# Projection, attention and gated FFN on eight cores: two gate/up units placed before the projection, and row tiles 4 to 15 turned by DMA

## The edit

- Before the projection, TensorE computes the gate/up units of blocks 0 and 1 for the first 512 rows (64 matmuls, `first_gate`, `first_up`), with their own weight buffers; the units that stand later move up by two, and 106 instead of 108 come after the product with W.
- Row tiles 4 to 15 are turned by `dma_start_transpose` on SyncE's queue, from `xn_t` into `xnT_lo` or `xnT_t`; TensorE's matmuls with the identity and ScalarE's copies for them are gone.
- The first four row tiles have a place of their own each, and tile 0 is loaded in two halves. The copies of the turned tiles 0, 1 and 3 are VectorE's, that of tile 2 ScalarE's, and the turned groups use all eight PSUM banks.
- ScalarE runs one small Ln before the first statistics come in.
- The rows of head 0 are scaled by VectorE inside the loop over the units (behind the sums of unit 62), not behind it, and the first gate/up unit in head 0 uses other PSUM banks and waits for other semaphores.
- GpSimd's first loads wait for the third row tile instead of the second, and begin with the two weight blocks.

```diff
     x_t = [sb(f"x_t{i}", [128, 2048], F32, o)
-           for i, o in enumerate((160 * KB, 168 * KB, 192 * KB))]
+           for i, o in enumerate((160 * KB, 168 * KB, 192 * KB, 32 * KB))]
...
-        def turned_behind(i):
-            if 12 <= i < 56:
-                return ((4 + (i - 12) // 4, (i - 12) % 4),)
-            if i in (56, 57):
-                return ((15, 2 * (i - 56)), (15, 2 * (i - 56) + 1))
-            return ()
+        def x_place(tb):
+            return tb if tb < 4 else tb % 2
+        def x_landed(tb):
+            return 16 if tb < 4 else 16 * ((tb - 4) // 2 + 2)
+        def last_unit(tb):
+            return max(i for i, (tile, q) in enumerate(UNITS) if tile == tb)
+        def turn_bank(tb, grp):
+            return (2 + 4 * (tb % 2) + grp) % 8
...
+        def U(e):
+            return (1, 3)[e] if e < 2 else e + 2
+        LATE = EARLY + 2
...
-                if 4 * tb + grp >= 2:
-                    t.wait_ge(sem["xnT_set"], 4 * tb + grp - 1)
-                bank = 6 + grp % 2
+                if tb >= 2:
+                    t.wait_ge(sem["xnT_set"], 4 * (tb - 2) + grp + 1)
+                ofs = 512 * turn_bank(tb, grp)
                 for kk in range(4):
                     k = grp * 4 + kk
                     mm = t.matmul(
-                        PS[:, bank * 512 + kk * 128: bank * 512 + (kk + 1) * 128],
+                        PS[:, ofs + kk * 128:ofs + (kk + 1) * 128],
                         xn_t[tb % 2][:, 128 * k:128 * (k + 1)], ident[:, :],
                         start=True, stop=True)
                 mm.then_inc(sem["xn_turned"], 1)
@@ -228,8 +257,21 @@
             for tb in range(4):
                 for grp in range(4):
                     turn_xn(tb, grp)
+            t.wait_ge(sem["xnT_set"], 12)
+            t.wait_ge(sem["xnT_copied"], 4)
+            for b in range(2):
+                t.wait_ge(sem[f"first_in{b}"], 16)
+                for up in range(2):
+                    ofs = 512 * ((6 + 2 * b + up) % 8)
+                    for k in range(16):
+                        mm = t.matmul(PS[:, ofs:ofs + 512], wgu_first[b][:, up, k, :],
+                                      xnT_lo[:, k, 0:512], start=(k == 0), stop=(k == 15))
+                    mm.then_inc(sem["first_up" if up else "first_gate"], 1)
             for i, (tb, q) in enumerate(UNITS):
-                t.wait_ge(sem["xnT_set"], 4 * tb + 4)
+                if tb >= 4:
+                    t.wait_ge(xT_ld[tb % 2], 16 * ((tb - 4) // 2 + 1))
+                if i in (4, 5):
+                    t.wait_ge(sem["first_fused"], 2)
                 if i >= 6:
                     t.wait_ge(sem["rn_set"], i - 5)
                 pofs = unit_bank(i)
@@ -242,8 +284,6 @@
                                   whT[:, k, 512 * q:512 * (q + 1)],
                                   start=(k == 0), stop=(k == 15))
                 mm.then_inc(sem["w_done"], 1)
-                for tile, grp in turned_behind(i):
-                    turn_xn(tile, grp)
...
-                    if u == 0:
+                    if e == 0:
+                        t.wait_ge(sem["first_fused"], 2)
+                    elif e == 1:
                         t.wait_ge(sem["rn_set"], 64)
-                    elif u == 1:
-                        t.wait_ge(sem["xnT_set"], 64)
-                    elif u <= 16:
-                        t.wait_ge(sem["cs_copied"], u - 1)
-                    elif u == 19:
+                    elif e == 2:
+                        t.wait_ge(sem["early_gated"], 2)
...
-                    if h == 0 and s == 17:
-                        t.wait_ge(sem["rn_set"], 64)
...
-            for u in range(EARLY, 128):
+            for u in range(LATE, 128):
                 blk, half = divmod(u, 2)
-                pg = (u % 4) * 1024
+                pg = late_bank(u)
...
             def stats(tb):
-                v.wait_ge(x_ld[tb % 3], 16 * (tb // 3 + 1))
                 for c in range(4):
+                    if c == 0:
+                        v.wait_ge(x_ld[x_place(tb)], x_landed(tb))
+                    elif tb == 0 and c == 2:
+                        v.wait_ge(sem["x_in4"], 16)
                     v.bn_stats(ln_part[tb % 2][:, c, :],
-                               x_t[tb % 3][:, 512 * c:512 * (c + 1)]).then_inc(sem["ln_part"], 1)
+                               x_t[x_place(tb)][:, 512 * c:512 * (c + 1)]).then_inc(sem["ln_part"], 1)
...
+            def copy_xnT(tb, grp):
+                ofs = 512 * turn_bank(tb, grp)
+                v.wait_ge(sem["xn_turned"], 4 * tb + grp + 1)
+                v.tensor_copy(xnT_lo[:, 4 * grp:4 * (grp + 1), 128 * tb:128 * (tb + 1)],
+                              PS[:, ofs:ofs + 512]).then_inc(sem["xnT_set"], 1)
...
+            def first_gate(b):
+                ofs = 512 * ((6 + 2 * b) % 8)
+                v.wait_ge(sem["first_tanh"], b + 1)
+                if b:
+                    v.wait_ge(sem["first_fused"], b)
+                v.scalar_tensor_tensor(
+                    w_sq[1][:, :], w_sq[0][:, :], 1.0, PS[:, ofs:ofs + 512],
+                    ALU.add, ALU.mult).then_inc(sem["first_gated"], 1)
+            def first_product(b):
+                ofs = 512 * ((7 + 2 * b) % 8)
+                v.wait_ge(sem["first_gated"], b + 1)
+                v.wait_ge(sem["first_up"], b + 1)
+                v.scalar_tensor_tensor(
+                    fuse_at(b)[:, 0:512], PS[:, ofs:ofs + 512],
+                    hgu[:, b:b + 1], w_sq[1][:, :],
+                    ALU.mult, ALU.mult).then_inc(sem["first_fused"], 1)
...
             for tb in range(4):
                 stats(tb)
+            for tb in (0, 1):
+                for grp in range(4):
+                    copy_xnT(tb, grp)
+            for grp in range(4):
+                copy_xnT(3, grp)
             gains()
-            for i in range(64):
-                sums(i)
-                if i >= 1:
-                    norm(i - 1)
-                if i % 4 == 3 and 7 <= i < 55:
-                    stats((i - 7) // 4 + 4)
+            for b in range(2):
+                first_gate(b)
+                first_product(b)
...
-            turned_and_scaled(0)
+            for i in range(64):
+                sums(i)
+                if i >= 1:
+                    norm(i - 1)
+                if i % 4 == 3 and 7 <= i < 55:
+                    stats((i - 7) // 4 + 4)
+                if i == 62:
+                    turned_and_scaled(0)
             norm(63)
...
+            s.activation(rsv[0][:, 4:5], eps[:, 0:1], AF.Ln, bias=0.0, scale=1.0)
...
-                if tb >= 2:
+                if 2 <= tb < 6:
                     s.wait_ge(sem["xn_turned"], 4 * (tb - 1))
-                s.activation(xn_t[tb % 2][:, :], x_t[tb % 3][:, :], AF.Identity,
+                elif tb >= 6:
+                    s.wait_ge(xT_ld[tb % 2], 16 * ((tb - 6) // 2 + 1))
+                s.activation(xn_t[tb % 2][:, :], x_t[x_place(tb)][:, :], AF.Identity,
                              bias=sc[:, 1:2], scale=sc[:, 0:1]).then_inc(sem["xn_set"], 1)
...
             for tb in range(4):
                 normalize(tb)
-                for grp in range(4):
-                    copy_xnT(tb, grp)
...
+            for grp in range(4):
+                copy_xnT(2, grp)
+            s.wait_ge(sem["gq_set"], 4)
+            for b in range(2):
+                ofs = 512 * ((6 + 2 * b) % 8)
+                s.wait_ge(sem["first_gate"], b + 1)
+                if b:
+                    s.wait_ge(sem["first_gated"], b)
+                s.activation(w_sq[0][:, :], PS[:, ofs:ofs + 512], AF.Tanh, bias=0.0,
+                             scale=hsg[:, b:b + 1]).then_inc(sem["first_tanh"], 1)
...
-                for tile, grp in turned_behind(i):
-                    copy_xnT(tile, grp)
...
-            for tb in range(NTB):
-                if tb >= 3:
-                    y.wait_ge(sem["xn_set"], tb - 2)
-                if 4 <= tb < 7:
-                    y.wait_ge(wt_ld[(4, 6, 7)[tb - 4]], 16)
-                y.dma_start(out=x_t[tb % 3][:, :],
-                            in_=x_in[128 * tb:128 * (tb + 1), :]).then_inc(x_ld[tb % 3], 16)
+            def load_x(tb):
+                y.dma_start(out=x_t[x_place(tb)][:, :],
+                            in_=x_in[128 * tb:128 * (tb + 1), :]).then_inc(x_ld[x_place(tb)], 16)
+            y.dma_start(out=x_t[0][:, 0:1024], in_=x_in[0:128, 0:1024]).then_inc(x_ld[0], 16)
+            y.dma_start(out=x_t[0][:, 1024:2048],
+                        in_=x_in[0:128, 1024:2048]).then_inc(sem["x_in4"], 16)
+            for tb in range(1, 4):
+                load_x(tb)
+            y.wait_ge(sem["xn_set"], 2)
+            for tb in (4, 5):
+                y.wait_ge(wt_ld[(4, 6)[tb - 4]], 16)
+                load_x(tb)
+            for tb in range(4, NTB):
+                y.wait_ge(sem["xn_set"], tb + 1)
+                if tb >= 10:
+                    y.wait_ge(sem["w_done"], last_unit(tb - 2) + 1)
```

(158 more changed lines are left out.)

8 lines of the change are left out of this document (3 added, 5 removed).

## What the kernel has to compute

```python
xn = layernorm(x)                                  # x: (4, 2048, 2048) f32
# attention with one weight W (2048 x 2048), 16 heads of 128
w = (xn @ W.T)                                     # split into heads
q, k, v = rms_norm(w, g1), rms_norm(w, g2), rms_norm(w, g3)
att = q @ k.T / sqrt(128)
score = softmax(att, axis=-1) + softmax(att, axis=-2)
s = (score @ v) @ W
# FFN with int8 weights, 8192 wide
gate = silu((xn @ w_gate) * s_gate)
up = (xn @ w_up) * s_up
g = silu(((gate * up) @ w_down) * s_down)
out = x + s * g
```

## The kernel as it stood

| what | value |
|---|---|
| time, median of 3 runs | 2089.32 us (2087.88 to 2090.29) |
| time of the profiled execution | 2081.72 us |
| its span, slowest core | 2080.2 us (cores 2074.1 to 2080.2) |
| PE busy | 2014.4 us, 97% of the span, 10384 matmuls |
| DVE busy | 698.6 us, 34% |
| ACT busy | 677.1 us, 33% |
| DMA busy share, first slices of 52 us | 0.9, 0.7, 0.1, 0.1 |
| chain that ended last | PE 94%, ACT 3%, issue 1%, DMA 1% |

### Profiler output for the unedited kernel

The page is one execution under the profiler, slowest core; times in us unless marked ns, Lnnn a source line. Parts: engine busy times, 40 slices in busy tenths (PEclk is TensorE's granted clock), DMA queues, the critical chain, the costliest instruction groups (busy, mean ns, idle before and its releaser), DMA issues.

```text
span 2080.2 us, 27087 instructions; the slowest of 8 cores (2074.1 to 2080.2 us)
## 1 busy us (share of the span) xinstructions
PE 2014.4 (97%) x10384; PEld 924.3 (44%) x10384; DVE 698.6 (34%) x887; ACT 677.1 (33%) x1251; POOL 92.3 (4%) x175
## 2 busy tenths in 40 slices
PE   4999989999999999999999999999999999999998
PEld 2444434444444444444444444444444444444443
DVE  2554526889998871111111111111111003030303
ACT  4455559999999920010101010100101000000000
POOL 1000000000000020000000000000000000000000
PEclk9999999999999999999999999999999999999999
DMA  9711021122122161122122211222122326262622
GB/s 182 166 61 61 21 61 41 42 52 49 45 52 52 42 126 47 41 112 81 65 77 81 81 70 72 81 81 76 66 81 81 132 71 182 72 181 75 177 73 71
DMA packets 83342, 170.81 MB, mean 82 GB/s; under 512 B 38800, under 2 KB 51344, under 8 KB 72848
## 3 DMA queue, kind: packets, MB, share of 16 engines
q0 software_dynamic: 31360, 117.45, 19.2%
q1 hardware_dynamic: 50704, 51.39, 9.1%
q10 hardware_dynamic: 1152, 0.23, 0.1%
HBM read 114.53 MB, written 12.58 MB: 61 GB/s over the span
## 4 chain that ended last, share of the span: by engine, by line
PE 94%; ACT 3%; issue 1%; DMA 1%; DVE 0%; POOL 0%; ACTq 0%; DVEq 0%; POOLq 0%
PE PS L404 18%; PE PS L408 18%; PE PS L424 16%; PE PS L241 11%; PE PS L323 8%; PE PS L280 6%; PE PS L438 5%; PE PS L386 5%; PE PS L254 5%; ACT E L762 1%; PE PS L349 1%; PE PS L222 1%; ACT PS L762 0%; PE PS L306 0%; DMA ws<-ws_in 0%
## 5 line engine op out<-in xcount | busy, mean ns | idle before, releaser
L404 PE MATMUL PS<-xnT_lo,wgu 128*128 128x512 bf16 x1728 | 390.6, 379 | 0.0
L408 PE MATMUL PS<-xnT_lo,wgu 128*128 128x512 bf16 x1728 | 390.6, 379 | 0.0
L546 DVE SCALAR_TENSOR_TENSOR E<-f_bc,rS,E 128x1024 bf16<-128x1024 f32 x256 | 312.4, 1276 | 1.7
L642 DVE SCALAR_TENSOR_TENSOR fuse_d<-PS,suv,silu_t 128x512 bf16<-128x512 f32 x108 | 81.1, 751 | 664.1 <-ACT silu_t L777 664.1
L777 ACT ACTIVATE silu_t<-PS,sgv 128x512 f32<-128x512 f32 x108 | 74.2, 687 | 664.3 <-PE PS L408 664.2
L762 ACT ACTIVATE E<-PS,shift 128x1024 bf16<-128x1024 f32 x256 | 284.8, 1125 | 6.0 <-PE PS L323 3.0
L424 PE MATMUL PS<-wdb,fuse_d 128*128 128x512 bf16 x1280 | 276.9, 379 | 0.0
L404 PEld LDWEIGHTS PS<-xnT_lo,wgu 128*128 128x128 bf16 x1728 | 169.1, 98 | 203.8
L408 PEld LDWEIGHTS PS<-xnT_lo,wgu 128*128 128x128 bf16 x1728 | 169.0, 98 | 203.9
L323 PE MATMUL PS<-rnT,rnTq 128*128 128x512 bf16 x768 | 229.3, 380 | 9.1 <-DVE rnTq L512 3.0
L424 PEld LDWEIGHTS PS<-wdb,fuse_d 128*128 128x128 bf16 x1280 | 125.2, 98 | 151.1
(11 more groups left out here) (81 smaller groups left out, 1208.0 us busy)
## 6 DMA issues: line engine op xcount, KB each, us to landing
wgu<-wgu_in POOLq DMA_DIRECT2D x64, 1024.0 KB, 4.9
wdb<-wd_in POOLq DMA_DIRECT2D x64, 512.0 KB, 3.5
x_t<-x_in SPq DMA_DIRECT2D x16, 1024.0 KB, 5.6
whT<-wt_in POOLq DMA_DIRECT2D x8, 1024.0 KB, 22.3
xr_t<-x_in SPq DMA_DIRECT2D x32, 256.0 KB, 6.3
out<-outs_t SPq DMA_DIRECT2D x32, 256.0 KB, 3.8
ws<-ws_in POOLq DMA_DIRECT2D x18, 256.0 KB, 14.3
s_dram<-s_stage SPq DMA_DIRECT2D x8, 512.0 KB, 2.8
```

Of the source, the lines that this page charges most:

```text
L404: t.matmul(PS[:, pg:pg + 512], w[:, 0, k, :], xnT_lo[:, k, 512 * half:512 * (half + 1)], start=(k == 0), stop=(k == 15))
L408: mm = t.matmul(PS[:, pg + 512:pg + 1024], w[:, 1, k, :], xnT_lo[:, k, 512 * half:512 * (half + 1)], start=(k == 0), stop=(k == 15))
L546: v.scalar_tensor_tensor(E[:, e_slot(h, row), :], f_bc[:, :], rS[h % 2][:, rb:rb + 1], E[:, e_slot(h, row), :], ALU.add, ALU.mult).then_in ...
L642: v.scalar_tensor_tensor(fuse_at(blk)[:, 512 * half:512 * (half + 1)], PS[:, pu:pu + 512], suv[:, blk:blk + 1], silu_t[u % 2][:, :], ALU.m ...
```

## Forecast, written ahead of the run

TensorE, busy for 97% of the span, was taken to set the end. Opening 7, turning 33.5 and head 0 4.5, less 1 for larger loads, made 44 us faster: 2045 us, range 2037 to 2056.

## Measured

Faster: a run takes 1.7% less time than it did.

The changed kernel takes 2054.81 us (median of 2052.68, 2053.99, 2055.64 and 2176.57 us) against 2089.81 us before: ratio 0.983, 95% interval 0.9811 to 0.9849, 35.0 us faster.

A forecast was written before the change was run, and what follows sets the result against it.

The forecast's parts named there:

- The turning: TensorE's turning of row tiles 4 to 15: 18.2 us of matmuls and waits of 10.3 and 5.0 us go, 33.5 saved.
- The transposes by DMA: Row tiles 4 to 15 in the projection: each transpose issued at least two units of 3.45 us before use, no wait expected.
- The opening: Start of the kernel: fourth tile's rows land near 20 us, useful matmuls start near 31.5 us, a gain of 7 us.
- The 1 us that the larger loads were to take back: Loads of the opening: two more weight blocks share them with those feeding the projection, costing 1 us.
- Head 0: Start of attention: 3.05 us wait for scaled rows and 2.8 us of slow slots go, ScalarE returns about one; 4.5 saved.

## Looking back

### Why the prediction was right, and its gain nine microseconds too large

The forecast was 44 us faster, 2045 us, in a range of 2037 to 2056; measured were 35.0 and 2054.8 us. The main cause of the gain is that TensorE no longer turns row tiles 4 to 15 and no longer waits for the copies: with that part alone the kernel took 2053.1 us on a chip where the kernel before took 2080.2, 27.1 us less; with everything but that part, 2072.9 us, 7.3 less. The mechanism of each term and their order were right, and the sizes were too large. That the time lies inside the range, by 1.2 us, is in part luck: what cores 4 to 7 lost to the granted clock (some 7 us, last point below) and the 10 us between the two sessions of the kernel before are both larger than that.

Core 1, whose granted clock is 0.999 before and after, shows where the time went. The marks are the first and last starts of a line's matmuls; the last column leaves out the 13.8 us of the two gate/up units (64 matmuls at 0.2157 us), which only change places.

| stage on core 1, us | before | after | saved |
|---|---|---|---|
| start to the first matmul of projection or gate/up | 37.7 | 32.6 | 5.1 |
| to the last matmul of the projection | 251.0 | 236.4 | 28.4 |
| to the first matmul of the product with W (attention) | 474.1 | 473.0 | 1.1 |
| product with W | 117.8 | 116.6 | 1.2 |
| to the last matmul | 1187.7 | 1173.9 | 0.0 |
| to the end of the span | 6.9 | 6.5 | 0.4 |
| span | 2075.2 | 2039.0 | 36.2 |

The marks of the projection, before (first fence) and after (second), in the line view of core 1:

```profile
L241 PE MATMUL PS<-whT,xnT_lo x512: 376/379/631, 37.7 to 160.2; 128*128 128x512 bf16 x171
...
L241 PE MATMUL PS<-whT,xnT_t x512: 376/379/379, 162.0 to 288.7; 128*128 128x512 bf16 x171
```

```profile
L283 PE MATMUL PS<-whT,xnT_lo x512: 379/379/379, 48.2 to 158.5; 128*128 128x512 bf16 x171
...
L283 PE MATMUL PS<-whT,xnT_t x512: 379/379/379, 158.7 to 269.0; 128*128 128x512 bf16 x171
```

- **The turning, forecast 33.5, measured 28.** This is the term that was mis-sized most. The forecast added the 18.2 us that the trace of the kernel before lists as busy for 192 turning matmuls and the 15.3 us of waits behind them. But the listed durations overlap with those of the next matmuls: a group of four turning matmuls is listed with 0.39 us, and moves the next unit back by 0.22 us, 10.6 us for 48 groups instead of 18.2. The same list shows that such figures can't be added: from 74 to 292.6 us, a stretch of 218.6 us, they give 80.5 + 114.9 + 18.2 us busy and 15.3 us idle, 228.9 in all, without the 3.05 us of head 0. A unit that waited for a copy started 1.64 us late, 0.22 of it for the group, so the twelve waits are really 12 * (1.64 - 0.22) = 17 us, and a run tells the two apart: with each group only turned one unit sooner, still by TensorE, the kernel took 2063.3 us instead of 2080.2, 16.9 less. The remaining 10 are the matmuls. The Trainium skill's page "TensorE: Matmul & The Clock Gate", section "Wait — 56ns, not 53.3ns?", gives 55.6 ns from start to start for back-to-back matmuls of 128 columns at the full clock; the trace agrees with 0.22 us for four. The Trainium skill's page "Perfetto Trace Analysis", in its note at the head, calls matmul busy time a bad metric of how close a kernel is to roofline, because matmuls are pipelined; the overlap in these rows agrees.
- **The transposes by DMA cause no wait, as forecast.** They land after a median of 4.3 us (5.5 at most on core 7), and the projection after has no idle time in the view of waits. The tightest is tile 15's, issued at 243.1 us, by an estimate from the spacing of the matmuls some 6.7 us before its first use. What they cost falls on the DMA, whose share rose from 0.17 to 0.42.
- **The opening, forecast 7, measured 4.5 to 8.3 by core, 5.1 on core 1.** With a place of their own the fourth tile's rows were to land near 20 us, and useful matmuls to start near 31.5. The rows came when expected on core 7 (statistics at 20.23 us, gate/up at 31.00), but on core 2 the third tile's rows made VectorE wait to 19.87 us and gate/up began at 34.1. The 11 us from the fourth tile's statistics to the first useful matmul stayed, because most of the copies moved into VectorE's queue, behind the statistics. Over the cores the start went from between 37.3 and 38.9 us to between 30.6 and 34.1 us. The 1 us that the larger loads were to take back did not show: the projection waits for no weights.
- **Head 0, forecast 4.5, measured 1 to 4.** The forecast took the first matmul's wait of 3.05 us for the scaled rows and 2.8 us of slow slots behind it, less about one. The wait is gone, but ScalarE sets the pace of head 0 (on core 7 after, the third slot waits 1.42 us for its first exponential), and this exponential still follows the last square root: on core 1 it came 3.58 us behind the start of the last square before and 2.07 after, 1.5 us sooner. The rest of the term was a fall of the granted clock behind the wait, which the profiled core of before showed and cores 1, 4, 6 and 7 did not: from the last matmul of the projection to the product with W those four needed 474 us, and the four with the fall 475.6 to 477.1. With the scaling alone put back behind the loop the same stretch grew by 1.6 us on the one core where the clock did not fall behind the wait, and by 2.6 to 3.2 us on the seven where it did.
- **What the slowest core added.** In the changed kernel's runs of 2052.7 to 2055.6 us cores 4 to 7 had a granted clock of 0.992 to 0.995, and in the profiled one they needed 479 to 480 us from the last matmul of the projection to the product with W, where cores 0 to 3, at 0.998 or more, needed 473: some 7 us of the time. The same program thus ran without this on half of the chip, and with one line put back (head 0 scaled later), in a later session, it took 2047.9 us with 0.997 or more on all cores, so the program alone does not bring it; what does is open. The kernel before was at 2080 us there and at 2090 beside the first runs of the changed one, so the base moved too; whether it had the same falls in those is open, since only the profiled one shows its cores. The changed kernel itself was not timed again in the later session.

### What to carry to other kernels

To price work that is to leave a busy TensorE, take the distance from the start of one unit to the next, with and without that work in between; busy time and idle time of matmul groups overlap and don't add up. Ask first whether the wait alone can go: turning each group one unit sooner, a change of a few numbers in one function, gave 17 of the 27 us that the DMA transposes gave. And where a wait on one engine is removed, look at what the next engine in the chain was doing meanwhile; only the part by which that engine starts sooner is saved.

### What the runs showed of the hardware

Twelve transposes of 128x2048 bf16 raised the DMA share from 110 to 290 us from 0.17 to 0.42 (53 to 100 GB/s, slowest cores) without a visible cost to TensorE, which waits for nothing in the projection after. From 110 to 250 us on core 1 the share is 0.40 with the turning by DMA as the only change, and 0.17 with the turning alone put back on TensorE.

On cores 4 to 7 of the changed kernel's profile the granted clock fell to 0.81 for some microseconds at a time in the middle of gapless matmuls, as these stretches of core 7 show (window, length, busy time of each engine, then granted clock, DMA share and GB/s; shares over 1 are as the view prints them).

```profile
36.00:43.00 7.00, 7.00 (x34) 3.16 (x33) 1.44 (x2) 1.97 (x2) 0.87 (x1) 1.00 1.14 166
44.00:47.30 3.30, 3.30 (x14) 1.37 (x13) 0.69 (x1) 0.49 (x1) 0.87 (x1) 0.81 1.18 170
...
69.00:73.00 4.00, 4.00 (x17) 1.63 (x16) 1.28 (x2) 0.95 (x3) 0.00 (x0) 0.81 1.18 172
420.00:425.00 5.00, 5.00 (x24) 2.05 (x22) 5.00 (x6) 5.00 (x10) 0.00 (x0) 0.95 0.61 221
425.00:430.00 5.00, 5.00 (x22) 2.15 (x21) 5.00 (x5) 4.31 (x9) 0.00 (x0) 0.87 0.00 0
```

In the attention such falls came seven times, on the four cores within about 10 us of each other, and on cores 0 to 3 not at all. Summed over stretches of 5 us, the missing share of the clock makes 7.0 to 7.4 us on each of the four, about the 7 us by which their attention was longer. The falls shown come in or right behind a burst of loads, but core 0 had bursts alike (DMA share 1.15 from 44 to 47.3 us, 0.75 from 420 to 425) at a granted clock of 1.00, so a burst alone does not bring them.

The page "TensorE: Matmul & The Clock Gate" of the Trainium skill (section "Seeing it yourself") tells of a peak-current limit that takes a whole die to 13/16 of the clock; the 0.81 and the four cores agree with it, though no trace here names the limiter. That it holds while the load lasts does not agree: here each fall was over in a few microseconds, and TensorE on core 7 is 98% busy at a mean of 0.993.
